# Layer 0 of a graph network with layer norm: more places for table tiles and one-hots

**Trace summary.** How to read it: one execution, slowest core, us unless ns; L and a number is a source line. 1 busy time by engine, 2 the same in 40 slices (tenths; PEclk the granted TensorE clock), 3 DMA queues, 4 the chain that set the end, 5 groups by cost and what they waited for, 6 DMA issues and landing times.

```text
span 845.8 us, 17239 instructions
## 1 busy us (share of the span) xinstructions
PE 751.3 (89%) x4008; PEld 522.7 (62%) x4008; DVE 678.7 (80%) x2329; ACT 531.7 (63%) x985; POOL 343.6 (41%) x679
## 2 busy tenths in 40 slices
PE   5786999999999499898998799998999899999990
PEld 3565888888888277777776544443444466666660
DVE  7764888898884188889898868886888699999993
ACT  2232555454447256566656568785878599999992
POOL 1665677767777434344434200000000044545451
PEclk9988999999999699999999899998999999999996
DMA  8999788877436466666666310000000289999972
GB/s 281 295 309 295 253 279 251 263 232 242 143 106 201 144 196 182 200 194 206 188 202 185 116 38 0 0 0 0 0 0 0 64 283 326 327 324 320 318 287 104
DMA packets 71326, 155.54 MB, mean 184 GB/s; under 512 B 10470, under 2 KB 11454, under 8 KB 71284
## 3 DMA queue, kind: packets, MB, share of 16 engines
q1 hardware_dynamic: 65012, 142.14, 53.1%
q0 software_dynamic: 6272, 12.91, 4.7%
HBM read 90.32 MB, written 64.39 MB: 183 GB/s over the span
## 4 chain that ended last, share of the span: by engine, by line
PE 31%; DVE 23%; issue 5%; DMA 3%; ACT 2%; POOL 1%; DVEq 1%; SPq 0%; POOLq 0%; ACTq 0%
PE ps L1305 20%; DVE oneh L972 8%; DVE oneh L1056 7%; PE ps L1258 3%; DVE h L1070 3%; DVE stats L980 2%; PE ps L1254 2%; PE ps L1245 2%; DMA tabr<-edge_table 1%; PE ps L1238 1%; DMA h<-in_x 1%; DVE h L1043 1%; PE ps L1328 1%; PE ps L1320 1%; POOL h L591 0%
## 5 line engine op out<-in xcount | busy, mean ns | idle before, releaser
L562 POOL DMA_INDIRECT edge_table<-rows,posI x196 | 188.7, 963 | 94.7 <-issue 63.4
L980 DVE BATCH_NORM_STATS2 stats<-h (+1 forms) x288 | 195.4, 690 | 32.5 <-ACT h L770 31.5
L1305 PE MATMUL ps<-h,oneh 128*128 (+1 forms) x384 | 170.5, 606 | 7.5 <-DVE oneh L1024 7.5
L770 ACT ACTIVATE h<-ps,bias 128x512 f32 (+1 forms) x192 | 131.9, 687 | 41.8 <-PE ps L1305 35.0
L853 DVE CUSTOM_DVE_ANT_0 junk<-ohh,ps 128x392 bf16<-128x392 bf16 x196 | 109.6, 559 | 48.8 <-PE ps L1160 47.7
L972 DVE SCALAR_TENSOR_TENSOR oneh<-lo_row,tabr,ps 128x128 f32<-128x128 f32 x392 | 108.2, 339 | 48.1 <-DMA tabr<-edge_table 24.1
L1305 PEld LDWEIGHTS ps<-h,oneh 128*128 128x128 f32 x384 | 74.3, 195 | 99.9 <-issue 96.0
L591 POOL TENSOR_TENSOR h<-h,xr 128x512 f32<-128x512 f32 x58 | 73.7, 1270 | 122.6 <-ACT xr L732 109.3
L1258 PEld LDWEIGHTS ps<-oneh,tabr 128*128 128x128 f32 x784 | 102.6, 194 | 22.0 <-issue 16.5
L1258 PE MATMUL ps<-oneh,tabr 128*128 128x128 f32 (+1 forms) x784 | 104.4, 277 | 0.1
L1328 PEld LDWEIGHTS ps<-ident,stage 128*128 128x128 f32 (+1 forms) x592 | 76.7, 193 | 44.3 <-ACT stage L781 25.3
(11 more groups left out here) (153 smaller groups left out, 1184.4 us busy)
## 6 DMA issues: line engine op xcount, KB each, us to landing
xr<-in_x SPq DMA_DIRECT2D x100, 256.0 KB, 4.0
tabr<-edge_table SPq DMA_DIRECT2D x98, 258.0 KB, 3.4
h<-in_x SPq DMA_DIRECT2D x90, 256.0 KB, 4.1
out<-h SPq DMA_DIRECT2D x90, 256.0 KB, 4.3
edge_table<-zero SPq DMA_DIRECT2D x28, 790.1 KB, 10.7
er<-in_edge_attr SPq DMA_DIRECT2D x24, 512.0 KB, 5.0
edge_table<-zero SPq DMA_DIRECT2D x2, 1580.2 KB, 12.9
edge_table<-rows,posI POOLq DMA_INDIRECT x196
```

Source lines behind the costliest of these rows:

```text
L562: pool.indirect_dma_start(out=table[:, :], out_offset=bass.IndirectOffsetOnAxis(ap=posI[0:tp(t), t:t + 1], axis=0), in_=rows[0:tp(t), b % ...
L770: nc.scalar.activation(hcol(q), ps[:, s, 0:HT * pn], ACT.Relu, bias=bias[:, l:l + 1]).then_inc(hr[l], 1)
L980: nc.vector.bn_stats(dst, hcol(q)).then_inc(stl[l], 1)
L1305: nc.tensor.matmul(ps[:, s, 0:HT * pn], WS, hcol(q), start=True, stop=True).then_inc(mm[l], 1)
```

**Old kernel.**

| what | us |
|---|---|
| median of 3 runs | 848.91 (845.37 to 851.32) |
| time of the profiled execution | 847.93 |
| its span | 845.8 |
| first to last one-hot of layer 0 (L972) | 291.0 to 479.6 |
| PE, DVE, ACT, POOL busy in the whole span | 751.3, 678.7, 531.7, 343.6 |

**Task.**

```python
# x: 50000 x 128, src: 25000 segment numbers, edge_attr: 25000 x 128
sums = segment_sum(edge_attr, src); cnt = segment_sum(1, src)
v_e = sums / maximum(cnt, 1)
out = concat([x, v_e, u[batch]], axis=1)           # batch is all zeros
for W, b, g, bt in three layers:
    out = relu(out @ W.T + b)
    out = batchnorm(out, g, bt)                    # over all 50000 rows
x = layernorm(x + out)
```

**Change tried.** For steps before LATE, table pieces rotate through seven places and one-hots through four; the three and two new places lie in `h`, where the results of the last six x tiles are written later. From LATE on there are four and two places, as before. VectorE forms the one-hots of step j+2 in its step j instead of those of j+1. The three additional first loads come after the four others, once the counts are in, and ahead of two loads of x. LATE is step 77 of 98.

```diff
+    KEPT = 6
+    LATE = xat[NBF - MORE - KEPT] - 3
+    tslot = [j % (PER + 3) if j < LATE else j % PER for j in range(NH)]
+    oslot = [j % PER if j < LATE else j % 2 for j in range(NH)]
+    tuse = [tslot[:j].count(k) for j, k in enumerate(tslot)]
+    tbefore = [max([i for i in range(j) if tslot[i] == k], default=-1) for j, k in enumerate(tslot)]
+    obefore = [max([i for i in range(j) if oslot[i] == k], default=-1) for j, k in enumerate(oslot)]
...
+        extra = h[:, (NBF - MORE - KEPT) * HC:(NBF - MORE) * HC]
+        tplace = [tabr[:, k, :] for k in range(PER)] + [extra[:, k * HT * RW:(k + 1) * HT * RW] for k in range(3)]
+        oplace = [oneh[:, k, :] for k in range(2)] + [extra[:, 3 * HT * RW + k * HC:3 * HT * RW + (k + 1) * HC] for k in range(2)]
...
-                    wait(sp, mz_done, j - 3)
+                    wait(sp, mz_done, tbefore[j] + 1)
                     n, t = HT * RW, order[j][0]
-                    sp.dma_start(tabr[:, j % PER, :], tab[:, t * n:(t + 1) * n]).then_inc(tab_in[j % PER], 16)
+                    sp.dma_start(tplace[tslot[j]], tab[:, t * n:(t + 1) * n]).then_inc(tab_in[tslot[j]], 16)
...
-            load_table(0)
-            for j in range(1, PER):
+            for j in range(PER):
+                load_table(j)
+            sp.wait_ge(r_in, 16 * 9)
+            for j in range(PER, PER + 3):
                 load_table(j)
             for n in range(len([j for j in xat if j < 3])):
                 load_x(n + 2)
             for j in range(NH):
-                load_table(j + PER)
+                for i in range(PER + 3, NH):
+                    if tbefore[i] == j:
+                        load_table(i)
...
             def onehots(j):
-                s = j % PER
-                dve.wait_ge(tab_in[s], 16 * (j // PER + 1))
+                dve.wait_ge(tab_in[tslot[j]], 16 * (tuse[j] + 1))
                 dve.wait_ge(rb_done, j + 1)
-                wait(dve, mz_done, j - 1)
+                wait(dve, mz_done, obefore[j] + 1)
...
             onehots(0)
+            onehots(1)
             for j in range(NH + 5):
-                if j + 1 < NH:
-                    onehots(j + 1)
+                if j + 2 < NH:
+                    onehots(j + 2)
```

More of the change, by code:

```diff
@@ L217, in gnn_resnorm_kernel @@
         x2_in = [sem(f"x2_in{i}") for i in range(BANKS)]
-        tab_in = [sem(f"tab_in{i}") for i in range(4)]
+        tab_in = [sem(f"tab_in{i}") for i in range(PER + 3)]
         w12_in, w12T_done, w12_ok = sem("w12_in"), sem("w12T_done"), sem("w12_ok")
@@ L972, in onehots @@
                     last = nc.vector.scalar_tensor_tensor(
-                        out=oneh[:, s % 2, c], in0=lo1_row[:, 0:pn], scalar=tabr[:, s, i * RW + D:(i + 1) * RW],
-                        in1=ps[:, 1 + s % 2, c], op0=ALU.is_equal, op1=ALU.mult)
+                        out=oplace[oslot[j]][:, c], in0=lo1_row[:, 0:pn], scalar=tplace[tslot[j]][:, i * RW + D:(i + 1) * RW],
+                        in1=ps[:, 1 + j % 2, c], op0=ALU.is_equal, op1=ALU.mult)
                 last.then_inc(oh0_ready, 1)
@@ L1257, in mz @@
                 for i in range(HT):
-                    last = nc.tensor.matmul(ps[:, 4 + s, i * pn:(i + 1) * pn], tabr[:, s, i * RW:i * RW + D],
-                                            oneh[:, s % 2, i * P:i * P + pn], start=n is None, stop=True, skip_group_check=True)
+                    last = nc.tensor.matmul(ps[:, 4 + s, i * pn:(i + 1) * pn], tplace[tslot[j]][:, i * RW:i * RW + D],
+                                            oplace[oslot[j]][:, i * P:i * P + pn], start=n is None, stop=True, skip_group_check=True)
                 last.then_inc(mz_done, 1)
```

**After the run.** The edit saved 2.5% of the run time.

| | before | after |
|---|---|---|
| median of 4 runs, us | 848.71 | 828.47 |
| range, us | 845.37 to 851.32 | 824.08 to 830.01 |
| profiled execution (span), us | 847.93 (845.8) | 829.36 (827.2) |
| last x product of layer 0 begins, us | 478.90 | 459.93 |

The ratio is 0.9746, with a 95% interval of 0.9694 to 0.9799: faster, and by about 20 us where 11 were forecast. An x product is the multiplication of a half tile of x by the weights, in an x step.

The account below looks back on a forecast made before the run. The prediction took layer 0 as bound by the hand-over between TensorE and VectorE; 10 to 11 us from faster steps and about 1 us from table places gave 848.9 - 11.5, about 837.5; it predicted 838 us, range 831 to 846.

Parts of the forecast that it names:

- the two-way wait: Layer 0: TensorE waits for one-hots, VectorE for the table matmul of the step before last; the change removes VectorE's wait.
- the last 21 steps: End of layer 0, with the old places and a stall near 460 to 470 us: keep their time.
- the additional loads at the start: Three loads may hold up x loads; with the steady pace unchanged, about 853 us; chance 0.05 for slower by over 1%.
- the stall: In layer 0's last 21 steps, near 460 to 470 us, where the clock fell to 0.83; expected to keep its time.
- the work that five steps hold: Layer 0 until step 77: TensorE about 8.6 us, VectorE 8.35; five steps fall from 9.37 to 8.6 to 8.75 us.
- The table places: Layer 0: seven places remove small stalls on table loads, about 1 us; loads at 200 GB/s can follow the faster pace.

**Why the time fell by twice what was forecast.**

**Main cause: four places for one-hots instead of two.** With two, VectorE could form a set only when the table product of two steps earlier was done, and TensorE could go on only when the set was there, so each engine waited for the other in turn. That it is the long x steps and the short other ones which two places cannot even out fits these waits; no run changed the sequence of the steps to test it. Five steps took 9.37 us though neither engine needs more than 8.15. With the four places they took 8.15 us over the 75 steps of layer 0 that have them, and the time fell from 848.71 to 828.47 us. Two kernels that differ in the one-hot places alone, both with seven table places and with VectorE's list in the old order, took 844.34 us with two (ratio to the kernel before 0.9982, 0.9945 to 1.0019) and 829.78 us with four (0.9768, 0.97 to 0.9837), at 9.37 and 8.15 us for five steps. Leave the one-hot places and take the table places away, and the ratio is 0.986 (0.9816 to 0.9904): more than half of the gain.

**The mechanism was forecast rightly.** The prediction named the two-way wait, said that the change removes no work, that the last 21 steps, which have the old places, keep their time (39.80 us from step 77's product with x to the last one before, 39.95 after), and that the additional loads at the start would at worst cost some time there (step 2's product with x began at 297.70 us before and 297.72 after). Two of these agreements are less than they look. In the last 21 steps the new order of VectorE's list, which the prediction gave no effect, saved 0.78 us in ten steps (18.73 before, 17.95 after), and the part with the stall took 0.9 us more; that the sum stayed is in part luck. And in the profiled executions of the seven kernels step 2's product began between 296.04 and 301.66 us, so one pair of executions does not rule out a cost of a microsecond or two.

**The term that was mis-sized: the work that five steps hold.** The prediction took TensorE's as 8.6 us and VectorE's as 8.35, from their busy time of 17.8 to 18.4 in 20 us (TensorE's 17.81 alone gives 8.34, its 18.41 gives 8.63), and so expected 0.7 us less for five steps and 10 to 11 in all. The new pace was 8.15 us: averaged over the 75 steps five of them took 1.28 us less (141.40 us for the 75 before, 122.26 after), 19.1 us in all. With half of the columns left out of VectorE's statistics the pace stayed at 8.15, so that is TensorE's limit; with two table products left out of TensorE's work in each x step the pace was 8.13, with no gap on VectorE, so that is VectorE's. The busy time was too high because it counts the tail of each group of instructions, in which the next could have begun. The timeline of TensorE in the changed kernel shows it, with start and duration in front (L1273 is the table products, L1260 the spreading of the counts, L1253 the transposes of x, L1269 the product with x):

```profile
402.13 1.05 PE L1273 MATMUL ps<-h,tabr 128*128 128x128 f32 x8
...
403.02 0.38 PE L1260 MATMUL ps<-xr,pick 126*128 126x512 bf16 x1
...
403.24 0.60 PE L1253 MATMUL ps<-ident,xr 128*128 128x128 f32 x4
...
403.68 1.02 PE L1269 MATMUL ps<-stage,W0aT 128*128 128x512 f32 x2
...
404.54 1.05 PE L1273 MATMUL ps<-h 128*128 128x128 f32 x8
```

The table products last 1.05 us and the next group starts 0.89 us after their start; the spreading lasts 0.38 and takes 0.22, the transposes 0.60 and 0.44, the product with x 1.02 and 0.86. Five steps, two of them with x, are 5 x (0.89 + 0.22) + 2 x (0.44 + 0.86) = 8.15 us. The same sum without the four table products that were left out above, 0.22 us each, is 7.27 us; from step 2 to step 12 of that kernel, where VectorE had got ahead before its first statistics were due, five steps took 7.26. These distances could be read before, wherever the kernel did not wait. Each wait adds one such tail to the busy time; back to back they are hidden. The Trainium skill, Perfetto Trace Analysis, section Identifying the Most-Contended Engine, says that matmul busy time is not a good measure of how near TensorE is to its limit, because pipelined instructions look smaller in the trace, and points to the arithmetic done as a share of the peak and to the busy time of the weight loads. The trace agrees on the measure, but here the matmuls looked larger. These are the busy times of 320 to 420 us, of the kernel before and of the changed one (PE, PEld, DVE, ACT, POOL, then granted clock, DMA share, GB/s):

```profile
320.00:420.00 100.00, 90.32 (x603) 74.01 (x602) 88.08 (x267) 62.04 (x106) 40.66 (x32) 1.00 0.67 198
```
```profile
320.00:420.00 100.00, 100.00 (x705) 84.80 (x704) 100.00 (x307) 72.07 (x123) 47.17 (x38) 1.00 0.75 226
```

The weight loads rise from 74.01 to 84.80 us, so the kernel before ran at 87% of the pace that TensorE reached. Five steps took 9.48 us on average in this stretch (x products at 325.59 and 420.37 us, ten groups of five apart), and 8.15 / 9.48 is 86%; the matmuls' 90.32 us left only 10% to be gained.

**The wait to read was that of the weight load.** In the same 100 us of the kernel before, these were the waits between the two engines (L1245 is the spreading of the counts, L972 the one-hots, L1258 the table products):

```profile
PEld ps L1245 <- DVE oneh L972: 13.6, 21, 1.5
...
PE ps L1245 <- DVE oneh L972: 9.7, 21, 1.3
DVE oneh L972 <- PE ps L1258: 9.1, 9, 1.1
```

The weight load is the first thing TensorE does of the spreading; it waited 13.6 us in 100, and 9.48 x (1 - 0.136) is 8.19 us, within 0.04 of what came. The row of the matmul, 9.7 us, has the tails taken off and gives 8.56, the forecast's figure. The weight loads of the table products waited for one-hots too, 1.4 us in sum; that is left out here, because such waits stay at full pace (2.9 us in the same 100 us of the changed kernel). This rule was found after the result and has been tried on this one stretch.

**The table places were given the wrong weight, too.** The prediction had 1 us for them, from the small stalls before, and said that the loads could follow the faster pace, since they ran at 200 GB/s; that figure holds all transfers, those of x too. Alone they are worth nothing that can be measured: VectorE's waits for table pieces, 1.1 us in 100 before, went away and the pace stayed at 9.37 us. But with four one-hot places and only four table places five steps took 8.71 us on average: VectorE waited ten times in 100 us for a table piece, 4.0 us in sum, where it waited for none with seven. That kernel took 835.51 us where one with both kinds of places took 829.78 on the same chip, 5.7 us less; by the traces the 75 steps took 130.61 and 122.25 us, 8.4 us less. Places that gained nothing at the old pace did so at the new one.

**Forming the one-hots two steps ahead did nothing where there were four places.** With all the places and the old order of VectorE's list the kernel took 829.78 us, ratio 0.9768 (0.97 to 0.9837), at the same 8.15 us for five steps. With two places the order does count: in the ten steps from step 77 on, where the old places are back, five took 9.37 us with the old order and 8.98 with the new one. An estimate from these two figures is that the new order alone, with no place added, would have saved some 6 us over the 75 steps; no run shows it.

**What to carry to other kernels.**

Where two engines hand work back and forth and both look nearly full, busy time overstates their work by a tail for every wait; take the distances from start to start where nothing waits, and sum the work of a whole period for each engine: the larger sum is the pace that more places can reach. The waits of the weight loads came to the same figure here. Then ask what the next transfer or buffer allows at that pace, not at the old one: a ring that is long enough now may be the next limit.

**What the runs showed of the hardware.**

Durations that overlap the start of the next instruction are found on VectorE too, in a smaller measure. In the kernel before, where VectorE did not wait:

```profile
404.72 0.69 DVE L980 BATCH_NORM_STATS2 stats<-h 128x6 f32<-128x512 f32 x1
405.32 1.11 DVE L972 SCALAR_TENSOR_TENSOR oneh<-lo_row,tabr,ps 128x128 f32<-128x128 f32 x4
406.34 0.69 DVE L980 BATCH_NORM_STATS2 stats<-h 128x6 f32<-128x512 f32 x1
```

A group of four one-hots is shown with 1.11 us, yet the statistics behind it start 1.02 us later, and 0.69 us of statistics are followed by one-hots after 0.60. Five steps hold one of each per step, 5 x (1.02 + 0.60) = 8.10 us, next to the 8.13 us at which VectorE alone set the pace.

In the kernel with two table products left out of each x step TensorE was shown busy for 18.80 of 20 us, though its work by start-to-start distances was 8.15 - 4 x 0.22 = 7.27 of 8.13 us, 89% and not 94%.
